# Delta rule links of 96 by 96, stages with semaphores of their own, and a later wait for weights in the route stage

## The chip, the cores and the metric

The kernel runs on one core of one Trainium2 chip. Its engines each follow a program of their own and meet by semaphores: TensorE (PE; PEld is its weight load), VectorE (DVE), ScalarE (ACT), GpSimd (POOL), and SyncE (SP), which here only issues DMAs. The metric is the time of one execution on the device in microseconds, lower is better.

## The reference

A language model's tower in float32 on 8 sequences of 512 tokens is computed, 128 wide: an embedding with four rounds of token attention; a layer with a projection, two delta rules with a feed forward between them; a mixture of 16 experts; a layer of three Mamba blocks beside an LSTM; and a second mixture of experts. The part that the change's matmuls belong to is the delta rule, one step for each token, for 8 heads of 64:

```python
def delta_rule(q, k, v, beta):
    def step(W, inp):
        qt, kt, vt, bt = inp
        wk = jnp.einsum('bhde,bhe->bhd', W, kt)
        v_new = bt * (vt - wk)
        W = W + jnp.einsum('bhd,bhe->bhde', v_new, kt)
        out = jnp.einsum('bhde,bhe->bhd', W, qt)
        return (W, out)
    ...
q, k = jax.nn.softmax(q, axis=-1), jax.nn.softmax(k, axis=-1)
beta = jax.nn.sigmoid(beta)
```

The route stage starts with two layer norms in a row and a router:

```python
h = layer_norm(x, ln_in_g, ln_in_b)
gate = jax.nn.softmax((h @ router_w + router_b) / TEMP, axis=-1)
```

## The kernel before

The program is a row of fifteen stages: setup, token attention, delta rule, mixture 1 route, mixture 1 expert, combine_ffn, three pairs of a mamba front and a mamba scan, closing route, mixture 2 expert and combine_store. Each stage opens its semaphores by name, writes one program for each engine inside a block (a barrier of all engines stands at its end), and then closes them. To close means that POOL clears each semaphore (line 34), all engines meet once more (line 35), and the names are given back, so that the next stage gets the same ones. The stages from setup to the last one have, in this order, 2, 52, 60, 50, 22, 16, 40, 27, 40, 27, 40, 27, 58, 23 and 3 names.

Who starts a stage: the token stage and both expert stages start with loads issued on SP. In the delta rule POOL sets `eps` and zeroes `XT` (lines 791, 792); ACT's first root waits for `eps`, DVE's `xh` (line 946) for ACT. Both combine stages start with gathers on POOL (line 1988). A mamba front starts on PE (line 1523). In a mamba scan PE spreads `bc`, ACT copies it to `mc_b_sb` and computes the decay (line 1683), POOL multiplies the rest of `dbu` (line 1662, two products), and DVE's scan (line 1765) needs decay and product. In the closing route ACT's copies of the LSTM rows (lines 2603, 2604) wait for a constant that POOL sets (line 2592), and its squares (line 2609) come behind them.

The delta rule works on 32 items of 128 tokens. For an item, DVE makes `A`, a strictly triangular 128 by 128 matrix for each of 8 heads, in blocks of 32. SP writes its four diagonal blocks out, POOL computes their inverses for four items at a time with column steps (lines 802, 806), and SP loads them into `XT`, whose other blocks stay zero (4 slots). PE's `links` (line 1092), in two halves of four heads, multiply `A` by `XT` into PSUM; ACT copies from it the blocks right of the diagonal into `nBT` (line 848): rows 0 to 32 i of columns 32 i to 32 (i + 1), for i = 1 to 3. `right_side` (L1101), three `block_row`s (L1114) and the products after them use it. PE works on several items in turns that are written out by hand: the scores of a new item stand beside the links of an older one. In the trace the turns are steady from about 330 to 600 us; from 640 to 712 us eight items are finished with no new ones behind them.

In the route stage SP issues twelve loads on the semaphore `w_in`; POOL sets two constants; ACT runs `root1` and `root2` (logarithm and exponential of variances that DVE computes from the residual `h`), `normal` (the normalised `x1h`), PE transposes it (line 2312), and ACT's `turned` (line 2123) scales it with the loaded gain and bias. ACT waits for the constants and for all of `w_in` ahead of its first root.

## Time and profile before

| | us |
|---|---|
| median of three executions | 2309.38 |
| lowest, highest | 2280.46, 2310.88 |
| the profiled execution | 2280.66 |
| its span in the trace | 2278.9 |

| engine | busy us | share of the span |
|---|---|---|
| PE | 1830.1 | 80% |
| PEld | 1177.0 | 52% |
| DVE | 1485.8 | 65% |
| ACT | 1081.8 | 47% |
| POOL | 1121.2 | 49% |

Busy time is the time in which the engine computes; clears and barriers are not counted. The shares are averages over stages with different limits. In a timeline a row is a run of like instructions: its start, its length, engine, line, what is written and read, how many, and in brackets how long the engine stood idle before and what ended this. By line, three durations are the shortest, the median and the longest.

### The profile page before, as it was taken

How to read it: one execution, taken by the hardware profiler on the slowest of the kernel's cores; microseconds unless marked ns; L12 is line 12 of the kernel's file. 1: busy time of each engine (PE TensorE's matmuls, PEld its weight loads, DVE VectorE, ACT ScalarE, POOL GpSimd, SP SyncE). 2: the span in 40 equal slices, each digit the busy share in tenths (PEclk: the TensorE clock that was granted, in tenths of full speed). 3: DMA queues.
4: the chain of work that ended last, by engine and by line, in shares of the span. 5: the costliest groups of instructions: out<-in, count | busy, mean ns of one | idle time of the engine just before them, and what ended most of it. 6: DMA issues, size and time to landing. Idle time of an engine off the chain costs nothing. (4 is left out here: it accounts for less than half of the span.)

```text
span 2278.9 us, 39789 instructions
## 1 busy us (share of the span) xinstructions
PE 1830.1 (80%) x13994; PEld 1177.0 (52%) x13994; DVE 1485.8 (65%) x2794; ACT 1081.8 (47%) x2732; POOL 1121.2 (49%) x1094
## 2 busy tenths in 40 slices
PE   7987799999975779666478776799985899975990
PEld 4544477777764569642122241466651566642550
DVE  4657877777522412146799968699967899954552
ACT  3662266666633324324666647355537555541110
POOL 4110746665560310140399951599941799934005
PEclk9997899999987579888599997699997899987995
DMA  8000111111210047410122200122200222202662
GB/s 299 5 1 10 45 31 36 35 30 36 51 39 8 25 134 222 121 27 18 32 85 80 82 29 2 57 84 75 78 17 2 77 75 77 73 17 76 195 180 67
DMA packets 196410, 149.85 MB, mean 66 GB/s; under 512 B 93378, under 2 KB 155545, under 8 KB 194696
## 3 DMA queue, kind: packets, MB, share of 16 engines
q1 hardware_dynamic: 191624, 138.68, 21.3%
q0 software_dynamic: 4608, 8.86, 1.3%
q8 instruction: 104, 1.70, 0.3%
q14 instruction: 74, 0.61, 0.1%
HBM read 108.86 MB, written 39.19 MB: 65 GB/s over the span
## 5 line engine op out<-in xcount | busy, mean ns | idle before, releaser
L1672 POOL TENSOR_TENSOR mc_hc<-mc_states,mc_c_sb 128x1024 f32<-128x1024 f32 x192 | 451.2, 2350 | 49.9 <-DVE mc_states L1765 35.8
L1765 DVE TENSOR_TENSOR_SCAN mc_states<-psum,mc_dbu 128x512 f32<-128x512 f32 x384 | 460.0, 1217 | 11.6 <-ACT psum L1683 5.3
L1803 PE MATMUL psum<-mc_hc,ident 128*128 128x512 f32 x768 | 423.5, 647 | 48.9 <-POOL mc_hc L1672 46.2
L1683 ACT ACTIVATE psum<-dt,a 128x508 f32<-128x508 f32 x384 | 261.3, 686 | 17.9 <-DVE mc_states L1765 16.6
L802 POOL TENSOR_TENSOR fw_tmp<-zeros 128x30 f32<-128x30 f32 (+14 forms) x240 | 123.8, 516 | 201.9 <-DMA zeros<-fw_blocks 183.7
L1662 POOL TENSOR_TENSOR mc_dbu<-dtu,mc_b_sb 128x384 f32<-128x384 f32 x192 | 191.2, 997 | 13.6 <-ACT mc_b_sb L1690 13.6
L1803 PEld LDWEIGHTS psum<-mc_hc,ident 128*128 128x128 f32 x768 | 123.3, 194 | 108.0 <-POOL mc_hc L1672 67.6
L840 ACT ACTIVATE fw_U<-psum 32x128 f32<-32x128 f32 x440 | 118.1, 268 | 96.4 <-PE psum L1101 48.7
L1751 DVE TENSOR_TENSOR mc_dbu<-psum,dtu 128x640 f32<-128x640 f32 x192 | 154.0, 802 | 8.4 <-PE psum L1783 8.3
L1690 ACT ACTIVATE mc_b_sb<-psum 128x192 f32<-128x192 f32 x192 | 63.5, 331 | 171.9 <-PE psum L1789 171.3
L806 POOL TENSOR_TENSOR zeros<-zeros,fw_tmp 128x30 f32<-128x30 f32 (+14 forms) x240 | 134.4, 560 | 18.8
L1988 POOL DMA_INDIRECT f_y<-slots_y,slots x32 | 31.2, 976 | 155.2 <-POOLq L35 146.0
L1988 POOL DMA_INDIRECT c_y<-slots_y,slots x32 | 30.3, 946 | 156.9 <-PEq L2009 147.5
L1311 POOL TENSOR_TENSOR dtu<-dt,u 128x1024 f32<-128x1024 f32 x12 | 28.1, 2342 | 152.5 <-DVE dt L1468 152.5
L1083 PE MATMUL psum<-fw_qkT 64*128 64x128 f32 x1024 | 79.2, 297 | 24.8 <-DVE fw_A L1012 24.0
L2437 ACT ACTIVATE e_up<-psum,e_b 128x256 f32<-128x256 f32 x128 | 56.8, 474 | 88.3 <-PE psum L2482 88.1
L1789 PE MATMUL psum<-bc,select 96*128 96x192 bf16 x192 | 49.3, 257 | 54.7 <-PEq L35 53.4
L1835 PEld LDWEIGHTS psum<-ls_parts,mc_half_ident 128*128 128x128 f32 x256 | 49.7, 198 | 73.1 <-DVE ls_parts L1757 56.0
L1083 PEld LDWEIGHTS psum<-fw_qkT 64*128 64x128 f32 x1024 | 66.2, 198 | 39.8 <-DVE fw_A L1012 26.7
L1821 PE MATMUL psum<-ls_hs,ls_whh 64*64 64x16 f32 x2048 | 85.7, 213 | 0.0
L2999 ACT ACTIVATE e_act<-psum 64x256 f32<-64x256 f32 x64 | 24.2, 378 | 129.2 <-PE psum L3044 129.2
L2447 DVE TENSOR_SCALAR e_xT<-psum,x_gb 128x256 f32<-128x256 f32 x32 | 17.4, 544 | 99.1 <-PE psum L2475 99.1
(440 smaller groups left out, 4180.3 us busy)
## 6 DMA issues: line engine op xcount, KB each, us to landing
mc_c_sb<-c_rows SPq DMA_DIRECT2D x192, 256.0 KB, 3.1
e_w<-in_L_ffn_ew SPq DMA_DIRECT2D x64, 256.0 KB, 3.1
slots_x<-zeros SPq DMA_DIRECT2D x12, 1024.0 KB, 14.6
e_x<-slots_x SPq DMA_DIRECT2D x96, 128.0 KB, 2.2
slots_y<-e_y SPq DMA_DIRECT2D x96, 128.0 KB, 1.9
e_w<-in_L_ffn_w SPq DMA_DIRECT2D x64, 128.0 KB, 2.2
fw_blocks<-fw_A SPq DMA_DIRECT2D x128, 32.0 KB, 1.7
zeros<-fw_blocks SPq DMA_DIRECT2D x8, 512.0 KB, 3.6
```

The costliest lines, as they stand in the source:

```text
L802: nc.gpsimd.tensor_tensor(part, z[:, u + 1:BLK, u:u + 1].to_broadcast([P, rows, u]), z[:, u:u + 1, 0:u].to_broadcast([P, rows, u]), ALU.mu ...
L806: nc.gpsimd.tensor_tensor(z[:, u + 1:BLK, 0:u], z[:, u + 1:BLK, 0:u], part, ALU.subtract).then_inc(s["subtracted"], 1)
L840: last = nc.scalar.activation(U[BLK * i:BLK * (i + 1), 2 * r:2 * r + 2, :], RU8[place(i, r), 2 * r:2 * r + 2, :], ACT.Copy)
L1083: last = nc.tensor.matmul(S[h % 2][:, h // 2, :], qkT[lo:lo + DH, 1, h // 2, :], qkT[lo:lo + DH, k, h // 2, :], start=True, stop=True)
L1662: nc.gpsimd.tensor_tensor(dbu[:, k % 2, :, SPLIT:GT], z["dtu"][:, :, c * GT + SPLIT:(c + 1) * GT], b_sb[:, k % 2, :].unsqueeze(1).to_broad ...
L1672: nc.gpsimd.tensor_tensor(hc[:, k % 2], states[:, k % 2], c_sb[:, k % AHEAD, :].unsqueeze(1).to_broadcast([P, HALVES, GT]), ALU.mult).then ...
L1683: nc.scalar.activation(decay4[:, f, :, 1:P], z["dt"][:, f, cols].rearrange("p (b t) -> p b t", b=GS)[:, :, 1:P], ACT.Exp, scale=z["a"][:, ...
L1690: nc.scalar.activation(b_sb[:, k % 2, :], rest_ps, ACT.Copy).then_inc(s["b_copied"], 1)
L1751: nc.vector.tensor_tensor(dbu[:, k % 2, :, 0:SPLIT], b_ps[k % 2][:, 0:SPLIT].unsqueeze(1).to_broadcast([P, HALVES, SPLIT]), z["dtu"][:, :, ...
L1765: nc.vector.tensor_tensor_scan(out=states[:, k % 2, f, :], data0=decay_ps[:, f, :], data1=dbu[:, k % 2, f, :], initial=0.0, op0=ALU.mult, ...
L1803: last = nc.tensor.matmul(y_ps[:, f, :], m.ident, hc[:, k % 2, f, :], start=(n == 0), stop=(n == NSTATE - 1), skip_group_check=True)
L1821: last = nc.tensor.matmul(step_ps[rows, q * BATCH:(q + 1) * BATCH], r["whh"][rows, q, rows], hs[rows, first_step + k, :], start=False, sto ...
```

## The change

Three edits. First, each opened stage gives its semaphores names with a number of their own, POOL still clears those of a stage behind its block, but the second barrier is gone and the names are given back only when the next stage closes. Two neighbouring stages so never share a semaphore. Second, `links` multiplies columns 0 to 96 of `A` by columns 32 to 128 of `XT`, which is all that the copies to `nBT` read. Third, in the route stage ACT's wait for `w_in` stands ahead of `turned(0)` and no longer ahead of `root1(0)`.

```diff
--- before.py
+++ after.py
@@ -24,17 +24,25 @@
     pass
 
 
+OPENED = []
+
+
 def open_semaphores(nc, names):
-    return {n: nc.alloc_semaphore(n) for n in names.split()}
+
+    OPENED.append(names)
+    return {n: nc.alloc_semaphore("%s_%d" % (n, len(OPENED))) for n in names.split()}
+
+
+RETIRED = []
 
 
 def close_semaphores(nc, sems):
 
+    while RETIRED:
+        nc.release_semaphore(RETIRED.pop())
     for s in sems.values():
         nc.gpsimd.sem_clear(s)
-    nc.all_engine_barrier()
-    for s in sems.values():
-        nc.release_semaphore(s)
+        RETIRED.append(s)
 
 
 def normalise_stats(nc, dve, psum, stats, moments, var_eps, s, count):
@@ -1089,7 +1097,7 @@
                     if half == 0:
                         pe.wait_ge(xt_in[j % SLOTS], 16 * NB * (j // SLOTS + 1))
                     for h in range(HH * half, HH * (half + 1)):
-                        last = nc.tensor.matmul(BT4[:, h % HH, :], A[:, j % LAG, h, :], XT[:, j % SLOTS, h, :], start=True, stop=True)
+                        last = nc.tensor.matmul(BT4[0:P - BLK, h % HH, BLK:P], A[:, j % LAG, h, 0:P - BLK], XT[:, j % SLOTS, h, BLK:P], start=True, stop=True)
                     last.then_inc(s["bt_mm"], 1)
 
                 def right_side(j):
@@ -2128,11 +2136,11 @@
 
                 nc.scalar.preload_act_table_set("natural_log_exp_and_others")
                 act.wait_ge(s["consts"], 1)
-                act.wait_ge(s["w_in"], 192)
                 root1(0)
                 root2(0)
                 root1(1)
                 normal(0)
+                act.wait_ge(s["w_in"], 192)
                 turned(0)
                 root1(2)
                 root2(1)
@@ -3092,6 +3100,8 @@
 
 
 def program(nc, io):
+    RETIRED.clear()
+    OPENED.clear()
     with ExitStack() as mem:
         m = Model()
         m.psum = mem.enter_context(nc.psum_tensor("psum", [P, 8, 512], FP32))
```

On POOL at the border from the delta rule to the route stage (the 60 clears are the rows of line 34, ISA) the order was this; `gather` is POOL's wait in a barrier for all other engines:

```order
525 L813 MEMSET fw_Y 128x32 [waits selected]
526 L746 UNCONDITIONAL_BRANCH
527 L34 ISA [waits barrier_Pool_Activation_PE_DVE_SP_gather]
528 L34 ISA x59
529 L2092 UNCONDITIONAL_BRANCH [waits barrier_Pool_Activation_PE_DVE_SP_gather]
530 L2094 MEMSET r_eps 128x1
531 L2095 MEMSET r_ones 128x128
532 L1979 DMA slots_x<-x1h,slots 8192x128 [waits slots_zeroed,xh_done,weights_done]
```

Now it is this:

```order
525 L821 MEMSET fw_Y 128x32 [waits selected_3]
526 L754 UNCONDITIONAL_BRANCH
527 L44 ISA [waits barrier_Pool_Activation_PE_DVE_SP_gather]
528 L44 ISA x59
529 L2100 UNCONDITIONAL_BRANCH
530 L2102 MEMSET r_eps 128x1
531 L2103 MEMSET r_ones 128x128
532 L1987 DMA slots_x<-x1h,slots 8192x128 [waits slots_zeroed,xh_done_4,rstd2_done_2]
```

The clears stand where they stood, and the wait of the second barrier behind them is gone.

On ACT at the start of the route stage stood:

```order
875 L2129 ACT_TABLE_LOAD
876 L2105 ACTIVATE r_log<-r_mom,r_eps 128x4 [waits mom_done,w_in,consts]
877 L2107 ACTIVATE r_r<-r_log 128x4 [waits ln1_done]
878 L2111 ACTIVATE r_log<-r_q,r_eps 128x4 [waits q_done]
879 L2113 ACTIVATE r_r<-r_log 128x4 [waits ln2_done]
880 L2105 ACTIVATE r_log<-r_mom,r_eps 128x4 [waits mom_done]
881 L2107 ACTIVATE r_r<-r_log 128x4 [waits ln1_done]
882 L2118 ACTIVATE x1h<-h,r_shift,r_rr 128x128 [waits shift_done]
883 L2118 ACTIVATE x1h<-h,r_shift,r_rr 128x128 x3
884 L2123 ACTIVATE x1T<-psum,x_gb 128x512 [waits xT_mm]
```

and now stands:

```order
875 L2137 ACT_TABLE_LOAD
876 L2113 ACTIVATE r_log<-r_mom,r_eps 128x4 [waits mom_done_4,consts_4]
877 L2115 ACTIVATE r_r<-r_log 128x4 [waits ln1_done_4]
878 L2119 ACTIVATE r_log<-r_q,r_eps 128x4 [waits q_done_4]
879 L2121 ACTIVATE r_r<-r_log 128x4 [waits ln2_done_4]
880 L2113 ACTIVATE r_log<-r_mom,r_eps 128x4 [waits mom_done_4]
881 L2115 ACTIVATE r_r<-r_log 128x4 [waits ln1_done_4]
882 L2126 ACTIVATE x1h<-h,r_shift,r_rr 128x128 [waits shift_done_4]
883 L2126 ACTIVATE x1h<-h,r_shift,r_rr 128x128 x3
884 L2131 ACTIVATE x1T<-psum,x_gb 128x512 [waits xT_mm_4,w_in_4]
```

The wait for `w_in` has moved from the first root to `turned(0)`, behind two roots of the first and one of the second group and `normal(0)`.

On PE in the delta rule, around the links of one item (line 1092), stood:

```order
326 L1068 MATMUL psum<-aw_beta,fw_hT 128x8 [waits v_done]
327 L1069 MATMUL psum<-aw_qkv,fw_hT 128x512
328 L1092 MATMUL psum<-fw_XT,fw_A 128x128 [waits xt_in0]
329 L1092 MATMUL psum<-fw_XT,fw_A 128x128 x3
330 L1083 MATMUL psum<-fw_qkT 128x128 [waits turned]
331 L1083 MATMUL psum<-fw_qkT 128x128 x7
332 L1052 MATMUL psum<-ident,fw_xh 128x128 [waits eb_done,xh_done]
333 L1092 MATMUL psum<-fw_XT,fw_A 128x128 [waits bt_done]
334 L1092 MATMUL psum<-fw_XT,fw_A 128x128 x3
335 L1083 MATMUL psum<-fw_qkT 128x128 [waits a_done]
```

and now stands:

```order
326 L1076 MATMUL psum<-aw_beta,fw_hT 128x8 [waits v_done_3]
327 L1077 MATMUL psum<-aw_qkv,fw_hT 128x512
328 L1100 MATMUL psum<-fw_XT,fw_A 96x96 [waits xt_in0_3]
329 L1100 MATMUL psum<-fw_XT,fw_A 96x96 x3
330 L1091 MATMUL psum<-fw_qkT 128x128 [waits turned_3]
331 L1091 MATMUL psum<-fw_qkT 128x128 x7
332 L1060 MATMUL psum<-ident,fw_xh 128x128 [waits eb_done_3,xh_done_3]
333 L1100 MATMUL psum<-fw_XT,fw_A 96x96 [waits bt_done_3]
334 L1100 MATMUL psum<-fw_XT,fw_A 96x96 x3
335 L1091 MATMUL psum<-fw_qkT 128x128 [waits a_done_3]
```

No row has moved; the eight links are 96 by 96.

## Rows read from the trace of the kernel before

**Rows 1.** The page: the span of the profiled execution.
```profile
span 2278.9 us, 39789 instructions
```

**Rows 2.** Instructions of line 34, all borders: durations in ns, first and last start.
```profile
L34 POOLq EVENT_SEMAPHORE_RANGE_CLEAR  x487: 44/44/48, 2.4 to 2278.6; - x163
```

**Rows 3.** Line 35, borders of setup stage (first row) and delta rule (others).
```profile
L35 POOLq EVENT_SEMAPHORE  x2: 17/17/17, 2.6 to 2.7; - x2
...
L35 POOLq EVENT_SEMAPHORE  x2: 17/17/17, 726.1 to 726.2; - x2
L35 SPq DRAIN  x1: 7/7/7, 721.5 to 721.5; - x1
```

**Rows 4.** Timeline at the border to the delta rule; last row: L946 by line.
```profile
168.99 3.51 POOL L792 MEMSET fw_XT<- 128x4096 f32 x1
...
170.97 1.61 DVE L946 TENSOR_SCALAR fw_xh<-aw_res,fw_mom,fw_rstd 128x128 f32<-128x128 f32 x1 [0.69 <-ACT fw_rstd L825]
...
172.72 0.45 PE L1052 MATMUL psum<-ident,fw_xh 128*128 128x128 f32 x1 [9.01 <-DVE fw_xh L946]
...
L946 DVE TENSOR_SCALAR fw_xh<-aw_res,fw_mom,fw_rstd x16: 312/338/1609, 171.0 to 340.5; 128x128 f32<-128x128 f32 x16
```

**Rows 5.** Timeline after the border from the delta rule to the route stage.
```profile
730.99 0.30 SPq L2090 DMA_DIRECT2D r_sb<-in_L_ffn_sb  x1
732.67 0.30 ACT L2105 ACTIVATE r_log<-r_mom,r_eps 128x4 f32<-128x4 f32 x1 [5.10 <-DMA r_sb<-in_L_ffn_sb]
...
736.38 1.09 PE L2312 MATMUL psum<-ident,x1h 128*128 128x128 f32 x4 [15.72 <-ACT x1h L2118]
```

**Rows 6.** Border to the first scan: its clears by line, then the timeline.
```profile
L34 POOLq EVENT_SEMAPHORE_RANGE_CLEAR  x40: 44/44/44, 1121.4 to 1124.5; - x40
...
1125.66 1.95 POOL L1662 TENSOR_TENSOR mc_dbu<-dtu,mc_b_sb 128x384 f32<-128x384 f32 x2 [4.65 <-ACT mc_b_sb L1690]
...
1128.49 2.34 DVE L1765 TENSOR_TENSOR_SCAN mc_states<-psum,mc_dbu 128x512 f32<-128x512 f32 x2 [2.11 <-ACT psum L1683]
```

**Rows 7.** Timeline after the border to the closing route.
```profile
2006.65 0.20 POOL L2592 MEMSET cl_ones<- 128x128 f32 x1
...
2012.30 0.60 ACT L2609 ACTIVATE cl_sq<-psum 128x512 f32<-128x512 f32 x1 [0.22 <-PE psum L2861]
```

**Rows 8.** Timelines: first work in combine_ffn, and in the second mamba front.
```profile
956.63 0.99 POOL L1988 DMA_INDIRECT f_y<-slots_y,slots  x1 [145.96 <-POOLq L35]
...
1345.42 0.79 PE L1523 MATMUL psum<-mwo,y 128*128 128x128 f32 x3 [3.58 <-PEq L35]
```

**Rows 9.** Windows: start:end, length, busy, clock; first row all instructions, others L1092 alone.
```profile
330.00:440.00 110.00, 106.59 (x1540) 81.76 (x1540) 80.12 (x155) 72.09 (x247) 62.02 (x109) 1.00 0.15 32
...
440.00:600.00 160.00, 22.18 (x168) 21.27 (x168) 1.00 0.19 41
600.00:640.00 40.00, 7.72 (x48) 6.66 (x48) 0.90 0.15 39
640.00:712.00 72.00, 23.91 (x128) 20.40 (x128) 0.84 0.11 22
sum 426.00, PE 76.12 PEld 69.40; mean PE 19.03 PEld 17.35
```

**Rows 10.** Weight loads by line, 407 to 417 us; one half of links in the timeline.
```profile
L1101 PEld LDWEIGHTS psum<-fw_vb,fw_XT x64: 106/110/110, 414.4 to 415.3; 128*32 128x32 f32 x64
...
L1092 PEld LDWEIGHTS psum<-fw_XT,fw_A x16: 190/192/247, 406.8 to 412.0; 128*128 128x128 f32 x16
...
406.92 1.06 PE L1092 MATMUL psum<-fw_XT,fw_A 128*128 128x128 f32 x8
```

**Rows 11.** Timeline of one steady turn.
```profile
408.50 0.45 ACT L884 ACTIVATE fw_xfT<-psum,aw_ffn_gb 128x128 f32<-128x128 f32 x1
...
409.00 1.16 PE L1143 MATMUL psum<-fw_xfT,aw_w 128*128 128x128 f32 x8
```

**Rows 12.** Timeline where the links wait for a transfer.
```profile
640.26 2.05 PE L1092 MATMUL psum<-fw_XT,fw_A 128*128 128x128 f32 x8 [5.13 <-DMA fw_XT<-fw_inverses]
```

## The prediction

> **What bounds the kernel now.** I read the page first. The profiled execution took 2280.66 us, 1.76 more than its span [rows 1]; all sums below are made against it. The runs shown have their median at 2309.38, because two of the three lie near 2310 and one at 2280.46; what parts these 1.3% no view says, so I carry the difference sum over to the median unchanged. No single engine is the bound: the bound is each stage's own chain, so I went to the three places that the diff touches.
>
> First, the borders. Line 34, the clearing of semaphores on POOL, has 487 instructions of 44 ns between 2.4 and 2278.6 us [rows 2], in fifteen borders of 2 to 60. Between the last instruction of a stage and the first of the next every engine stands: at the border behind the delta rule SP drained for line 35's barrier at 721.5 and POOL's last event came at 726.2, so 60 clears took about 4.75 us; at the setup border, with 2 clears, line 34 began at 2.4 and the event came at 2.7, some 0.37 us [rows 2, 3]. From the two, a border costs 0.22 + 0.0755 n us for n names. Over all, 15 x 0.22 + 487 x 0.0755 = **40.1 us** in which four engines stand for the fifth.
>
> Second, the wait on the weights in the route stage: ACT's first root ran at 732.67, when the last of twelve loads, issued at 730.99, had landed (releaser: DMA r_sb), and PE's first transpose waited for it until 736.38 [rows 5]. Third, the links of the delta rule: 256 matmuls in two passes each, 512 records, PE busy 76.12 us [rows 9].
>
> **The change: borders.** The clears stay on POOL; what goes is that others wait for them. POOL's own first work moves only from after the barrier to right after its clears: at the border of 60 its last clear and the release lie some 0.25 us apart (the 0.22 above), and that is all POOL gains. So a border is worth 0.22 + 0.0755 n where another engine starts the chain, and 0.25 where POOL does. One by one, by who starts the chain in the code and in the timeline:
> - Setup to token (2): SP's loads start it: **0.4**.
> - Token to delta (52 names, 4.15 at most): POOL. Its memset of fw_XT ran 168.99 to 172.50, behind the clears. DVE's xh at 170.97 took 1.61 us where the median of its like is 338 ns, and ended at 172.58, with the memset; PE's first transpose followed at 172.72 [rows 4]. ACT's first root waits for POOL's eps too. After: eps and memset come 0.25 earlier, xh is ready to issue at about 169.3 and again ends with the memset: **0.25**. Were xh not held by it, it would end at 169.7: 2.9. These are the ends.
> The Trainium skill ("SBUF — State Buffer", section "SBUF: two separate sides") states that VectorE and GpSimd share one port pair as an exclusive lock: the second one blocks for the whole instruction. By it the gain is 0.25, and the trace agrees with its 1.61 us; without the lock it would be 2.9. The sum does not need this rule; the row alone gives it.
> - Delta to route (60): 4.75, and the moved wait, below.
> - Route to expert (50): SP's loads of slots and weights start it. 4.0.
> - Expert to combine_ffn (22): POOL, whose gather is the first work at 956.63 [rows 8]: 0.25.
> - combine_ffn to front (16): 1.4.
> - Front to scan (3 x 40, up to 3.24 each): the first scan ran at 1128.49 on ACT's decay; POOL's dbu product, two of 0.98 us, began at 1125.66 [rows 6]. After, the others come 3.2 earlier, to 1125.2, but POOL has its clears until 1124.5 [rows 6] and its first product ends at 1125.6. The scan goes from 1128.49 to about 1125.7: 2.8 to 2.9 each, **8.6** for three.
> - Scan to front (2 x 27): PE starts it straight from the barrier (1345.42, releaser L35) [rows 8]: 2.25 each, 4.5.
> - Scan to closing (27, up to 2.25): ACT's copies of the lstm rows wait for POOL's cl_ones (2006.65) [rows 7], which gains 0.25, and for its table load, which gains 2.25; PE's product for L2609 (2012.30) gains 2.2. Between 0.25 and 2.25 I take **1.5**.
> - Closing to expert (58): 4.6, SP's loads. Expert to store (23): POOL's gathers, 0.25. End: 0.25.
> Sum: 0.4 + 0.25 + 4.75 + 4.0 + 0.25 + 1.4 + 8.6 + 4.5 + 1.5 + 4.6 + 0.25 + 0.25 = **30.8**, of the 40.1 that go. The rest is eaten by POOL, which is late next at five kinds of border.
>
> **The moved wait.** Nothing that root1, root2 and normal read comes by these loads. After, SP issues its loads 4.7 earlier, the last lands at about 727.9, and the chain has no weight in it: but ACT needs POOL's consts, which come after the 60 clears, at about 726.3. From the first root to PE's transpose it is 736.38 - 732.67 = 3.7 us [rows 5], so the transpose comes at 730.0. It gains 6.3 in all, 4.75 of it the border's, **1.55** the wait's own. Behind the moved wait ACT holds only `turned(0)`, which needs the transposes of 730.0 anyhow; the loads have landed 2 us before. Without that cover the wait would cost up to 1.55 again.
>
> **The links.** A weight load of 32 columns takes 110 ns, one of 128 takes 192 [rows 10]: 27 ns for 32 columns. The 8 records of a half run in 1.06 us, 275 ns the last: one each 112 ns, and a quarter of this is 28 ns. Both rows give the same price: 28 ns a record at clock 1.00, 0.22 us a half, up to twice that at the lower clock.
> In the whole stage that is a quarter of 76.12, **19 us, if PE alone were the bound**. It isn't: from 330 to 440 us PE is busy for 106.59 of 110 [rows 9], but ACT's xfT (408.50, 0.45 long) ends 50 ns before PE's L1143 at 409.00 [rows 11], and ACT's copies follow at other places of the turn. PE reaches these points earlier and waits there; A turn takes 15.2 us (168 records in 160 us [rows 9], 16 a turn) and would give 0.44; I take 0.1 to 0.14 of it as an estimate, for the 14 turns from 330 to about 550 us: **1.7**. The turns after it end in a wait of 5.13 us for the DMA of fw_XT [rows 12], behind POOL's inverses; what PE saves there (of 22.18 and 7.72) is given back, 0 gained. From 640 us PE drains eight items, 128 records of 23.91 us in all, clock 0.84 [rows 9]. Off 16 last records (0.37 each) 18 us are pitch, a quarter of it 4.5, and the last records are 0.04 shorter: 5.1. Some of it may be lost on the next XT transfer: I take **4.3**. Links: **6.0**, between 0 (nothing is cheaper, or ACT holds all) and 19.
>
> **Sum.** 30.8 + 1.55 + 6.0 = 38.4 us. 2280.66 - 38.4 = 2242; on the median, 2309.38 - 38.4 = **2271**.
>
> **The rivals.**
> (A) POOL's clears are hidden after all, and PE is the bound of the delta rule: 40.1 + 1.55 + 19 = 61, to 2249 (2220 beside the profiled one). For it: four engines stand at each border, and PE is busy 97% of the steady turns. Against: rows 4, 6 and 8, where POOL itself is the start, and rows 12.
> (B) The borders give half. The barrier had a use: engines that pass through it have time in which their next instructions come in, and starting at once they would stand 1 us at each of 13 borders. Against: at the setup border, 0.37 us long, its barrier gave them no such time either. 30.8 - 13 + 1.55 + 3 = 22: 2287.
> (C) The 96 by 96 matmuls are no cheaper or wholly covered by ACT: -32.4, 2277.
> (D) Slower. TensorE's clock stood at 1.00 (2.4 GHz) from 330 to 600 us while PE was busy for 97% of the time, and at 0.90 and 0.84 in the stretches with waits [rows 9]. Shorter links put gaps into every steady turn. If the clock falls to the drain's 0.84 over these 270 us, with PE the bound there, it costs 270 x (1/0.84 - 1) = 51 us, while the links give nothing: 2309.38 - 32.4 + 51 = 2328. It decides where it costs more than 32.4, from a mean clock of 0.89 down. Against: the new gaps are some 0.3 us in a turn of 15.2, which leaves PE 95% busy. The Trainium skill ("TensorE: Matmul & The Clock Gate", section "Part 1: The HAM clock gate (the "warmup" mystery)") has the granted clock follow how busy PE is kept; the rows bear the direction out, and whether 95% suffices no row here shows.
> (E) The change does not start the engines earlier, since the barrier at the end of each Block remains and waits for POOL. POOL reaches this one without clears pending, except where a stage is short; none is. Covered by (B).
>
> **How the numbers follow.** Forecast 0.62 (2271), A 0.10 (2249), B 0.17 (2287), C 0.07 (2277), D 0.04 (2328). The runs come in two groups 29 us apart, and the median of the next ones may fall in the lower: each case then is 2242, 2220, 2258, 2248, 2299. I give that 0.4. The range, 8 in 10: **2236 to 2286**; it leaves out A in the lower group (0.04), B in the upper (0.10) and most of D. Two per cent, about what a measurement of this kernel can tell from no change, is 46 us: faster lies below 2263. The forecast in the lower group (0.25), A in either (0.10), B and C in the lower (0.10) make 0.45; where the runs before fall in that group too, the gain is 1.7% and no more, so I say 0.41. Slower by 2% is D with more than its price, 0.02; the rest, 0.57, is within 2%.
>
> **What would show it.** In the trace after: line 34's successors stand at the start of each stage on POOL while the others have begun; line 35 is gone. DVE's xh takes longer, some 3 us, ending with the memset of fw_XT. ACT's first root of the route runs at the consts, not at a DMA, and PE's first transpose 3.7 us later. The first scan of each layer is released by POOL's L1662. The links' records are 28 ns closer, their PE time near 58 us, the wait behind fw_XT at 640 grows from 5.13 us to about 7, and the granted clock stays at 1.00 in the steady turns. The border parts are wrong if an engine's first instruction comes over 0.3 us after the last one's barrier event; the links' part is wrong if the steady turns lose more than 0.2 us each.

## The result and the profile after

| | median us | lowest to highest | executions |
|---|---|---|---|
| before | 2305.06 | 2279.2 to 2381.76 | 10 |
| after | 2244.96 | 2241.99 to 2253.64 | 10 |

The kernel is faster. The ratio is 0.9786, with a 95% interval of 0.9743 to 0.9829 (here and below a ratio leaves the longest executions out): 49 us. Whether the gain is above 2%, for which the prediction gave 0.41, stays open. The two medians lie 60 us apart, the two lowest times 37. The forecast was 38 us, and its range of 2236 to 2286 holds the measured median. The changed kernel lies in a band of 12 us where the kernel before spreads over 100, and that is the second half of this result: see the experiments.

The profiled execution of the changed kernel took 2250.43 us. In its trace every line number of a stage is 8 higher. Its page begins (against [rows 1]):

```profile
span 2248.6 us, 39625 instructions
```

The clears by line, in place of [rows 2]: they are all there and as long, and no row of the barrier of [rows 3] is left behind them.

```profile
L44 POOLq EVENT_SEMAPHORE_RANGE_CLEAR  x487: 44/44/48, 2.4 to 2248.6; - x163
```

The start of the delta rule, in place of [rows 4]. POOL began its memset behind the clears, DVE its xh 0.72 us later, and both ended at 175.6 to 175.7; PE came behind them:

```profile
172.09 3.51 POOL L800 MEMSET fw_XT<- 128x4096 f32 x1
...
172.81 2.88 DVE L954 TENSOR_SCALAR fw_xh<-aw_res,fw_mom,fw_rstd 128x128 f32<-128x128 f32 x1 [3.12 <-ACT fw_rstd L833]
...
175.83 0.45 PE L1060 MATMUL psum<-ident,fw_xh 128*128 128x128 f32 x1 [8.76 <-DVE fw_xh L954]
```

The route stage, in place of [rows 5]. The last load is issued at 723.39, ACT's first root goes at POOL's constant 0.12 us later and no longer at a DMA, PE's transpose comes 3.71 us behind it:

```profile
723.39 0.30 SPq L2098 DMA_DIRECT2D r_sb<-in_L_ffn_sb  x1
723.51 0.30 ACT L2113 ACTIVATE r_log<-r_mom,r_eps 128x4 f32<-128x4 f32 x1 [3.52 <-POOL r_ones L2103]
...
727.22 1.09 PE L2320 MATMUL psum<-ident,x1h 128*128 128x128 f32 x4 [9.34 <-ACT x1h L2126]
```

The first scan, in place of [rows 6]: it now has POOL's product as its releaser, where it was ACT's decay.

```profile
1110.62 1.96 POOL L1670 TENSOR_TENSOR mc_dbu<-dtu,mc_b_sb 128x384 f32<-128x384 f32 x2 [3.35 <-remote]
1111.71 2.34 DVE L1773 TENSOR_TENSOR_SCAN mc_states<-psum,mc_dbu 128x512 f32<-128x512 f32 x2 [2.43 <-POOL mc_dbu L1670]
```

The closing route, in place of [rows 7], from a stage start at 1978.61 (before: 2004.27): the constant comes behind the clears, and L2617 (2609 before) 7.00 us from the start where it was 8.03.

```profile
1981.03 0.20 POOL L2600 MEMSET cl_ones<- 128x128 f32 x1
...
1985.61 0.60 ACT L2617 ACTIVATE cl_sq<-psum 128x512 f32<-128x512 f32 x1
```

The first gather of combine_ffn and the first work of the second mamba front, in place of [rows 8]:

```profile
943.94 0.99 POOL L1996 DMA_INDIRECT f_y<-slots_y,slots  x1 [142.38 <-issue]
...
1326.50 0.68 PE L1531 MATMUL psum<-mwo,y 128*128 128x128 f32 x4 [1.42 <-PEq L1651]
...
1329.53 0.69 DVE L1422 BATCH_NORM_STATS2 mf_stats<-psum 128x6 f32<-128x128 f32 x3 [3.71 <-PE psum L1532]
```

The second front holds something that I had not costed. Of before, DVE's first statistics there stood at

```profile
1350.08 0.89 DVE L1414 BATCH_NORM_STATS2 mf_stats<-psum 128x6 f32<-128x128 f32 x4 [7.50 <-PE psum L1524]
```

which is 7.05 us behind the first clear (1343.03). After, it is 3.25 us (1329.53 - 1326.28): 3.8 us gained where the barrier had lasted 2.3. PE's first four transposes take 0.68 us in the row above and 1.00 in [rows 8]. TensorE's clock was still at 1.00 in the barrier (1343.03 to 1345.40) and fell at 1345.6, 0.2 us behind PE's first transpose; after, it first fell at 1336.2, 9.9 us into the stage (mean of the stage's first 20 us: 0.83 before, 0.91 after).

The links by windows, in place of [rows 9]; the stage is some us earlier at its end, so the bounds are:

```profile
440.00:596.00 156.00, 18.49 (x176) 17.98 (x176) 1.00 0.18 39
596.00:637.00 41.00, 6.58 (x48) 5.68 (x48) 0.92 0.17 41
637.00:712.00 75.00, 18.68 (x128) 15.67 (x128) 0.86 0.12 25
sum 426.00, PE 60.64 PEld 55.57; mean PE 15.16 PEld 13.89
```

One record's weight load and matmul in a steady turn, in place of [rows 10], 165 and 248 ns where they were 192 and 275, 27 less each:

```profile
L1100 PEld LDWEIGHTS psum<-fw_XT,fw_A x16: 163/165/219, 409.7 to 414.7; 128*96 128x96 f32 x16
L1100 PE MATMUL psum<-fw_XT,fw_A x16: 246/248/248, 409.8 to 414.8; 128*96 128x96 f32 x16
```

And the links that wait for the transfer, in place of [rows 12], 2.97 us now; [rows 11] have their like at 411.41 and 411.91, with the same 50 ns between ACT and PE.

```profile
641.32 0.93 PE L1100 MATMUL psum<-fw_XT,fw_A 128*96 128x96 f32 x4 [2.97 <-DMA fw_XT<-fw_inverses]
```

### The profile page after: what moved, and what is told of

Same layout as the page of the kernel before. It is cut to its first block and busy times, and to the rows that moved or that the text cites. A ratio compares the mean times of both kernels' runs of the same rounds, so it can differ in the third digit from the quotient of the medians.

```text
span 2248.6 us, 39625 instructions
## 1 busy us (share of the span) xinstructions
PE 1827.2 (81%) x13994; PEld 1167.2 (52%) x13994; DVE 1487.8 (66%) x2794; ACT 1082.3 (48%) x2732; POOL 1120.1 (50%) x1094
## 5 line engine op out<-in xcount | busy, mean ns | idle before, releaser
L1680 POOL TENSOR_TENSOR mc_hc<-mc_states,mc_c_sb 128x1024 f32<-128x1024 f32 x192 | 451.2, 2350 | 49.8 <-DVE mc_states L1773 30.2
L814 POOL TENSOR_TENSOR zeros<-zeros,fw_tmp 128x30 f32<-128x30 f32 (+14 forms) x240 | 132.3, 551 | 18.8
L1319 POOL TENSOR_TENSOR dtu<-dt,u 128x1024 f32<-128x1024 f32 x12 | 28.1, 2340 | 153.8 <-DVE dt L1476 153.8
L2455 DVE TENSOR_SCALAR e_xT<-psum,x_gb 128x256 f32<-128x256 f32 x32 | 17.4, 544 | 95.1 <-PE psum L2483 95.1
```

What stands on the lines that cost most here:

```text
L814: nc.gpsimd.tensor_tensor(z[:, u + 1:BLK, 0:u], z[:, u + 1:BLK, 0:u], part, ALU.subtract).then_inc(s["subtracted"], 1)
L1680: nc.gpsimd.tensor_tensor(hc[:, k % 2], states[:, k % 2], c_sb[:, k % AHEAD, :].unsqueeze(1).to_broadcast([P, HALVES, GT]), ALU.mult).then ...
```

## The experiments

The table gives the length of each stage, from the first clear ahead of it to the first clear behind it, in us. Its columns are the forecast for the border ahead of the stage (for the delta rule the links too), then the profiled executions with second barriers (eight traces), and those without (four; the kernel with one barrier put back counts up to the closing route). A stage that is lengthened by something told below, or that the kernel's own edit touches, is left out. The 87.9 of the route stage still has the early wait.

| stage | forecast | with barriers | without |
|---|---|---|---|
| delta rule | -6.25 | 552.7 to 556.5 (128 links), 548.4 (96) | 555.4 (128), 550.3 and 551.2 (96) |
| route | -6.3 | 92.3 to 96.8 | 87.9, 88.5, 90.3, 94.3 |
| expert 1 | -4.0 | 136.4 to 137.8 | 132.3 to 133.3 |
| combine_ffn | -0.25 | 80.0 to 80.9 | 80.0 to 80.8 |
| front 1 | -1.4 | 87.0 to 89.7 | 86.3 to 87.0 |
| scan 1 | -2.85 | 221.5 | 218.5 |
| front 2, front 3 | -2.25 each | 88.8 to 90.1 | 84.9, 84.7 |
| scan 2 and scan 3 together | -5.7 | 479.8 to 485.6 | 482.7 |
| closing route | -1.5 | 82.7 to 83.7 | 83.4 |
| expert 2 | -4.6 | 141.4 to 143.3 | 137.5 to 137.8 |

**A second look at the kernel before** (unchanged).

> The kernel before, a second profile. It shows how far two executions of one program part from each other, stage by stage. If the scans' and the token stage's lengths in the two traces of before and after (token stage +3.35 us, third scan +5.4 us against a border that should give -1.5 to -2.9) are scatter, this profile parts from the first one by some us in the same stages, and by less than 0.3 us in the delta rule and the route stage. If they belong to the change, all stages agree within 0.5 us.

It took 2283.73 us. Token stage 162.59 (162.63 in the first trace), closing route 83.32 (83.33), but the second scan 248.48 (245.56), and its sum with the third 485.6 (482.7). The token stage was 166.6 in the traces of two other kernels that do not touch it (links alone, wait alone), so its +3.35 is scatter. The delta rule (554.7 us, 556.5 in the first trace) and the route stage (95.3, 96.3) part by 1.8 and 1.0 us, where I had expected less than 0.3. The scatter of the scans has a cause, below.

**The borders alone.** The edits to open_semaphores and close_semaphores of the diff, nothing else.

> Only the semaphores with names of their own and the missing second barrier; 128 by 128 links, and ACT waits for the weights ahead of its first root. My sum: -30.8 us. Rival A (clears are hidden everywhere): -40. Rival B (engines that start at once stand for their instructions): -18. In the trace the delta rule stage is 0.25 shorter, the route stage 4.75 shorter with ACT's first root still released by the DMA of r_sb, the expert stage 4.0 shorter. If the runs near 2310 of before come with the second barrier, they are absent here; if they come with the chip, they are here as well, some 30 us above the others.

2252.53 us (2249.76 to 2255.98, 4 executions), 0.9858 (0.9794 to 0.9923) of the kernel before: -32 us by the ratio, -28 by the lowest times (2277.79). That fits 30.8, but the interval runs from -18 to -47 and by itself excludes neither rival. The traces do more. Behind the token stage this trace is 28.5 and 31.7 us shorter than the two traces of the kernel before. Rival A would have combine_ffn 1.9 us shorter, and it is as long as before. Rival B would have the first scan stage 1.0 us longer than forecast, and it is 218.5 for 221.5, -3.0 for -2.85. The expert stage was 133.33 against 136.4 to 137.8. The route stage's 87.9 lies 4.4 to 8.9 below its like, where I had 4.75, with ACT's first root still released by the DMA; its end scatters by some us in all kernels. No execution lay near 2310 or above, while 4 of the 13 beside it of the kernel before did.

**The links alone.** The edit of the line in `links`.

> Only the 96 by 96 links. My estimate: -6 us, all in the delta rule stage, of which some 1.7 in the steady turns up to 550 us and 4.3 in the drain behind 640 us; rival: PE is the bound and it gives 19; other rival: covered by ACT, or no cheaper, 0. The records are 28 ns closer. If the upper group of runs of before comes with the barriers, it is here too.

2279.93 us (2267.86 to 2382.04, 10 executions), 0.9955 (0.9919 to 0.9991): -10 us, with an interval from -2 to -18. The traces tell it closer. By line, over the stage:

```profile
L1092 PEld LDWEIGHTS psum<-fw_XT,fw_A x512: 159/165/286, 288.2 to 706.0; 128*96 128x96 f32 x171
L1092 PE MATMUL psum<-fw_XT,fw_A x512: 245/248/477, 288.7 to 706.0; 128*96 128x96 f32 x171
```

From PE's first transpose of the stage to the last output product, eight traces with 128 links gave 543.7 to 547.5 us (mean 546.1), four with 96 gave 539.5 to 542.6 (mean 541.4): **-4.7**. Cut at the records of the links: between the first and the 369th, 340.2 to 338.7 (-1.5; I had 1.7), from the 385th to the end, 79.65 to 76.5 (-3.2; I had 4.3). The second part is clear of the scatter (79.2 to 80.0 with 128 links, 76.1 to 77.2 with 96); the first isn't, since the traces with 128 links run from 338.7 to 341.4. Nineteen and nothing are both out. This kernel has the long executions, one of 2382 and one of 2304 in ten.

**The wait alone.**

```diff
                 act.wait_ge(s["consts"], 1)
-                act.wait_ge(s["w_in"], 192)
                 root1(0)
 ...
                 normal(0)
+                act.wait_ge(s["w_in"], 192)
                 turned(0)
```

> Only ACT's wait for the weights moved to turned(0); both barriers stand. ACT's first root runs at about 727.6 (table load and the moments) and no longer at 732.67, PE's first transpose comes at about 731.4, and turned(0) waits for the last load, at about 732.7 where it was 737.5: -4.8 us in the route stage, which is more than the 1.55 that it gives where the loads come 4.75 us earlier. Rival: the twelve loads take longer beside the engines' work, or something behind turned(0) is the bound, and it gives less than 2.

2279.47 us, one execution. The route stage took 91.46 us against 92.3 to 96.8, and PE's first transpose came 11.2 us from its start (721.67) where it was 14.9: -3.7. I had expected -4.8 for the stage. ACT's first root moved to where I put it, but the transpose was 1.5 us later than that, and its releaser is the DMA:

```profile
727.96 0.30 ACT L2105 ACTIVATE r_log<-r_mom,r_eps 128x4 f32<-128x4 f32 x1 [0.17 <-DVE r_mom L2170]
...
732.91 1.09 PE L2312 MATMUL psum<-ident,x1h 128*128 128x128 f32 x4 [12.02 <-DMA r_sb<-in_L_ffn_sb]
```

PE waits for the same twelve loads itself ahead of its first transpose, which I had overlooked. Beside the missing barrier it costs nothing, since the loads land earlier than x1h is there.

**Where the clears may stand.**

```diff
 def close_semaphores(nc, sems):
     while RETIRED:
         nc.release_semaphore(RETIRED.pop())
-    for s in sems.values():
-        nc.gpsimd.sem_clear(s)
-        RETIRED.append(s)
+    RETIRED.extend(sems.values())
+
+def clear_retired(nc):
+    for s in RETIRED:
+        nc.gpsimd.sem_clear(s)
```

with `clear_retired` called in each stage's POOL program behind its first instructions (constants, gathers, the first two products of a scan).

> The changed kernel with the clears of a closed stage moved into POOL's idle time of the next stage, behind its first instructions. POOL's own starts then come 3.7 us earlier in the delta rule, its consts in the route stage 4.2 earlier (3.3 of it count, the table load is next), its gathers in the two combine stages 1.6 each, in the closing route 1.0, in the scans some 0.3 each: -12 us against the changed kernel, to about 2233. Rival: POOL's start is covered by the next one in line and it gives less than 4.

2230.52 us (2225.39 to 2241.68), 0.979 (0.9751 to 0.9828); its profiled execution took 2229.2 where the changed kernel's took 2250.43. The start of the delta rule, whose stage begins 0.1 us ahead of the first row:

```profile
164.12 0.87 DVE L928 BATCH_NORM_STATS2 fw_stats<-aw_res 128x6 f32<-128x128 f32 x4 [0.60 <-PEq L171]
...
166.09 1.62 DVE L961 TENSOR_SCALAR fw_xh<-aw_res,fw_mom,fw_rstd 128x128 f32<-128x128 f32 x1 [0.69 <-ACT fw_rstd L840]
...
167.86 0.45 PE L1067 MATMUL psum<-ident,fw_xh 128*128 128x128 f32 x1 [5.07 <-DVE fw_xh L961]
```

PE's first transpose is 3.8 us from the start of the stage, 7.5 in the changed kernel. Behind the token stage, whose length scatters, the two traces part by 16.9 us (2063.4 against 2080.3), where I had expected 12. So POOL was late next at the borders, as the forecast said, and clears at this place cost some 17 us more. The times alone do not show it: the two kernels were timed in different sessions, and their ratios to the kernel before are alike (0.979 and 0.9786), since in the first session that kernel had more executions near 2310.

**The memset.** The changed kernel with fw_XT zeroed by two transfers from a tile of zeros in place of POOL's memset.

> The changed kernel without POOL's memset of fw_XT (3.51 us); two transfers from a tile of zeros write it. One look at the start of the delta rule. If the memset holds DVE's first xh, it takes 0.34 us where it took 2.88, and PE's first transpose comes 2.5 us earlier from the start of the stage; if xh was long for another reason (its first use, the eps), it stays at 1 to 3 us.

```profile
172.97 0.35 DVE L955 TENSOR_SCALAR fw_xh<-aw_res,fw_mom,fw_rstd 128x128 f32<-128x128 f32 x1 [3.12 <-ACT fw_rstd L834]
...
173.46 0.45 PE L1061 MATMUL psum<-ident,fw_xh 128*128 128x128 f32 x1 [6.23 <-DVE fw_xh L955]
```

It took 2246.98 us, one execution. xh took 0.35 us where it took 2.88, and PE's transpose came 5.0 us from the stage's start in place of 7.5 (7.7 before: 2.8 less, where the prediction had 2.9 for an xh that nothing holds). The memset held it. The Trainium skill ("SBUF — State Buffer", section "SBUF: two separate sides") has VectorE and GpSimd share one port pair as an exclusive lock; the trace agrees for this tensor_scalar. The first four batch-norm statistics were not held: they took 0.87 us where they started with the memset (before at 168.99, late clears at 164.12) and 0.87 us where they ran ahead of it (after, at 168.40).

**The clock.** The scans differ from trace to trace. The second scan of the changed kernel by windows (busy of PE, PEld, DVE, ACT, POOL, then the granted clock):

```profile
1411.00:1421.00 10.00, 7.27 (x53) 5.42 (x53) 6.75 (x13) 6.55 (x18) 4.97 (x4) 0.50 0.37 107
1421.00:1431.00 10.00, 10.00 (x52) 6.39 (x52) 6.30 (x9) 3.02 (x10) 6.88 (x5) 0.50 0.27 78
1431.00:1441.00 10.00, 10.00 (x55) 6.05 (x55) 6.27 (x10) 3.86 (x12) 5.07 (x3) 0.62 0.15 43
1441.00:1451.00 10.00, 10.00 (x86) 6.57 (x85) 9.24 (x14) 5.00 (x17) 8.60 (x7) 1.00 0.26 73
```

Here, and in all traces up to this point, the second and third scan start at 0.50 and rise to 1.00 once, 27 us from the start in this one, 34 in this kernel's third, 19 to 43 in the other kernels. A turn lasts 6.3 us at 0.50 and 3.3 us at 1.00. The length of the stage follows the rise: with second barriers it is 237.1 to 237.2 us where the clock rises at 19, 242.5 to 242.6 at 30 to 31, 245.4 to 245.6 at 36 to 37, and 248.5 at 43. So I tried to carry the clock over, in the kernel before, with ten matmuls more at the end of the second and third front.

```diff
                 step_in(3, 0)
                 step_in(3, 1)
+                if not first:
+                    pe.wait_ge(s["conv_done"], GROUPS)
+                    for k in range(8):
+                        nc.tensor.matmul(in_ps[0], z["w"][:, 0:P], m.xT[:, 3, :], start=True, stop=True)
+                    pe.wait_ge(s["dt_done"], GROUPS)
+                    for k in range(2):
+                        nc.tensor.matmul(in_ps[0], z["w"][:, 0:P], m.xT[:, 3, :], start=True, stop=True)
```

> The kernel before with idle TensorE time filled: in the second and third mamba front PE has nothing to do for some 14 us ahead of the scan, and here it runs ten more 128x512 matmuls there (their result is not used; the computation is unchanged). Both barriers, the 128 links and the early wait stay. Theory: the executions of before part from each other (2278 to 2387 us, mean clock 0.886 to 0.841) because TensorE's clock is at 0.50 when the second and third scan begin and rises at different turns; a turn takes 6.3 us at 0.50 and 3.3 us at 1.00. Then the scan stages come to 225 to 232 each from 237 to 248, the median falls by 30 us or more to some 2260, and no execution lies above 2290. Rival: the spread comes with the second barrier or from outside the chip; then it stays, with executions above 2300, and the time is that of before.

2312.49 us (2269.27 to 2393.41), 0.9993 (0.9963 to 1.0023) of before. The expectation failed in all its numbers: the scans took 245.55 and 237.10, and 4 of 12 executions lay above 2375. The windows around the border (1430.57) show the clock up at the front's end; it fell in the barrier, at 1433.1, and came back 34 us later.

```profile
1424.00:1430.00 6.00, 2.69 (x6) 0.68 (x4) 3.38 (x3) 0.00 (x0) 2.34 (x1) 1.00 0.00 0
1430.00:1436.00 6.00, 2.12 (x21) 1.56 (x21) 1.44 (x4) 1.75 (x5) 1.51 (x2) 0.76 0.20 43
1436.00:1442.00 6.00, 3.86 (x31) 3.04 (x29) 4.19 (x7) 3.88 (x11) 2.12 (x2) 0.50 0.71 138
```

> The same kernel as the one with idle TensorE time filled in the fronts, for a second profile. Five of its twelve executions lay near 2380 us with a mean clock of 0.847, so this one may catch such an execution. Theory of the clock: one stretch of some 200 us then stands at 0.50 that stands at 1.00 in the other profiles, and the stage it lies in is some 100 us longer, the others the same within 5 us. Rival: the 100 us are spread over all stages, or come as waits for DMAs.

2288.81 us, not a long one. (Of the first twelve executions four were long, not five.) Its third scan took 248.5 us and its second 237.0, the other way round than in the first trace of this kernel.

**A long execution.**

> The kernel before, a third profile, one execution. Seven of 31 executions of it lay near 2385. If it catches one, it shows where the 100 us are: by the theory of the clock in one stretch at 0.50. If not, it should agree with the other two within 5 us in each stage.

This one took 2360.53 us, mean clock 0.851. All its stages but one lie in the range of the other seven traces with barriers or within 0.9 us of it: the second expert stage took 215.38 us where they took 141.4 to 143.3 with the barrier ahead of it. Its windows (10 us each; the clock is the third number from the end), first of the kernel before in the undisturbed profile:

```profile
2087.60:2097.60 10.00, 2.22 (x7) 1.10 (x8) 0.85 (x2) 0.00 (x0) 0.00 (x0) 0.50 0.35 105
2117.60:2127.60 10.00, 10.00 (x52) 5.91 (x50) 5.38 (x15) 1.89 (x5) 0.00 (x0) 1.00 0.68 196
2177.60:2187.60 10.00, 10.00 (x52) 5.84 (x51) 5.38 (x15) 1.85 (x5) 0.00 (x0) 1.00 0.66 194
```

then of this execution:

```profile
2093.90:2103.90 10.00, 2.07 (x6) 1.10 (x7) 0.85 (x2) 0.00 (x0) 0.00 (x0) 0.50 0.36 105
2123.90:2133.90 10.00, 10.00 (x28) 5.34 (x28) 3.23 (x9) 1.13 (x3) 0.00 (x0) 0.50 0.37 113
2183.90:2193.90 10.00, 10.00 (x29) 5.38 (x28) 2.28 (x7) 1.13 (x3) 0.00 (x0) 0.50 0.35 106
2243.90:2253.90 10.00, 10.00 (x29) 5.20 (x28) 3.23 (x9) 0.76 (x2) 0.00 (x0) 0.50 0.34 106
2273.90:2283.90 10.00, 10.00 (x51) 5.91 (x50) 5.39 (x15) 1.89 (x5) 0.00 (x0) 1.00 0.68 193
```

The clock stayed at 0.50 for the first 175 us of the stage, and a turn of the loop is 3.66 us in place of 2.01; ACT's e_act in this execution,

```profile
2203.00 0.38 ACT L2999 ACTIVATE e_act<-psum 64x256 f32<-64x256 f32 x1 [3.29 <-PE psum L3044]
...
2206.66 0.38 ACT L2999 ACTIVATE e_act<-psum 64x256 f32<-64x256 f32 x1 [3.29 <-PE psum L3044]
```

and in the other:

```profile
2142.97 0.38 ACT L2999 ACTIVATE e_act<-psum 64x256 f32<-64x256 f32 x1 [1.64 <-PE psum L3044]
...
2144.98 0.38 ACT L2999 ACTIVATE e_act<-psum 64x256 f32<-64x256 f32 x1 [1.64 <-PE psum L3044]
```

Over the whole stage 1.65 us more a turn, for 64 turns, is 105 us: that is the distance of 2385 from 2280. The mean clocks fit: executions of the kernel before at 2272 to 2290 us had 0.879 to 0.888, those at 2378 to 2390 had 0.840 to 0.843. PE's records fill all of each window from the second on, in both. The clock did not fall at the border: it was at 0.50 from 2084.6 here and from 2076.1 in the other trace, 9 and 11.5 us ahead of the first clear (2093.90 and 2087.60). What differs is when it rose: at 2268.9 here, at 2100.0 there.

**One barrier put back.** The changed kernel, with

```diff
 def close_semaphores(nc, sems, meet=False):
 ...
+    if meet:
+        nc.all_engine_barrier()
```

and `meet=True` at the closing route's end alone.

> The changed kernel with the second barrier back at one border alone, from the closing route to the second expert stage (58 clears). Price by rows: 4.6 us, so 2250. A profile of the kernel before caught an execution of 2360 us, and its second expert stage ran at clock 0.50 for 160 us, 73 us longer than in the others; none of 25 executions without second barriers was above 2260, and of those of the kernel before about one in five was above 2360. If it is the start of the expert stage behind the 4.7 us of standing that lets the clock stay low, some of these twelve lie 70 to 110 us above the rest. If what comes ahead decides (the scans and the route), all lie within 15 us of each other.

Six executions: 2238.7, 2280.6, 2350.3, 2355.7, 2357.0, 2362.2. The profiled one had an expert stage of 245.95 us, at 0.50 to its end:

```profile
2060.30:2070.30 10.00, 1.49 (x5) 0.76 (x6) 0.49 (x2) 0.00 (x0) 0.00 (x0) 0.50 0.30 89
2150.30:2160.30 10.00, 10.00 (x30) 5.42 (x28) 2.68 (x8) 1.13 (x3) 0.00 (x0) 0.50 0.40 118
2290.30:2300.30 10.00, 10.00 (x29) 5.41 (x28) 2.99 (x8) 1.13 (x3) 0.00 (x0) 0.50 0.13 39
```

The other stages were within 6.5 us of the changed kernel's. The clock was at 0.50 from 2051.3, 9 us ahead of the first clear, as in the changed kernel (from 2053.0, first clear 2062.00), where it rose at 2070.1. The shortest execution, 2238.7, shows that the 4.6 us of the barrier are not what it costs. The changed kernel itself was not timed beside these six, which ran on another chip than the other experiments; the kernel before on that chip had 3 long executions of 17, no more than elsewhere.

**One barrier taken out.** The kernel before without that one barrier.

> The kernel before with that one second barrier taken out and all others left in. Price by rows: -4.6 us, so 2275 beside 2280. If the start of the second expert stage decides whether the clock stays at 0.50, no execution lies near 2385 while the kernel before beside it has some. If what comes ahead decides, it has them as before has.

2279.36 us (2273.11 to 2376.4), 0.9984 (0.9965 to 1.0003): its 4.6 us can't be told from nothing. One of 12 was long, of the kernel before beside it 3 of 17 above 2350. These two shares can't be told apart, so in the kernel before it is not shown that this one barrier matters; one long execution came without it. Counted over all: 14 of 65 timed executions of the kernel before were above 2340, 0 of 25 of the kernels without any second barrier (highest 2255.98).

**A kernel faster than both.** Late clears, no memset, the filled fronts, and seven 128x256 matmuls of filling in the first two turns of the second and third scan:

```diff
                     if lstm:
                         lstm_step(k)
+                    fill({0: 3, 1: 2}.get(k, 0))
 ...
+                    fill({0: 1, 1: 1}.get(k, 0))
```

> The changed kernel with the clears in POOL's idle time, without the memset of fw_XT, and with idle TensorE time filled in the second and third front and in the first two turns of the second and third scan (results not used; the computation is unchanged). Filling the fronts alone did not carry the clock over the scan's first turns. If it now stays at 1.00, turns of 6.3 us at the start of both scans become 3.3: -12 us for each, and with the memset's 2.5 the time is 2204. If the clock falls to 0.50 all the same, it is 2228.

2213.42 us (2209.53 to 2218.27), 0.9683 (0.9658 to 0.9709) of the kernel before, mean clock 0.909; I had expected 2204. The second scan's first windows (the stage starts at 1404.1):

```profile
1402.00:1408.00 6.00, 4.24 (x32) 2.33 (x30) 1.73 (x6) 3.43 (x9) 3.63 (x3) 1.00 0.34 79
1408.00:1414.00 6.00, 6.00 (x58) 4.50 (x58) 6.00 (x9) 3.89 (x13) 3.68 (x3) 1.00 0.35 107
1414.00:1420.00 6.00, 6.00 (x55) 3.94 (x54) 6.00 (x11) 3.04 (x10) 6.00 (x4) 1.00 0.46 107
```

From the first DVE scan to the last it is 220.07 and 219.58 us in the two stages; with the late clears alone 229.38 and 231.83. That is -9 and -12, where I had expected -12 each. Ahead of the second scan the clock rose in the front, at 1394.1, and stayed at 1.00 through the border and the scan. From the kernel with filled fronts alone this one differs by the missing barriers, the late clears and the fill in the turns (and by the links, the wait and the memset), and no run parts these. The memset's 2.5 us did not show here: the delta rule stage is as long as with the late clears alone (546.4 us in both).

## Why the forecast was right, and where not

- **Borders, 30.8.** Alone they gave 28 to 32. POOL was late next where I had it: at the delta rule (0.25 forecast; the memset held xh for 2.88 us), at the combine stage, and as the releaser of the first scan.
- **Single borders.** Scan 1: -3.0 for -2.85. Expert stages: -4.7 for -4.0 and -4.5 for -4.6. Route: PE's transpose came 8.56 us from the stage's start, 14.93 before: -6.4 for -6.3; the stage as a whole, whose end scatters, fell by 4 us in the mean (95.1 to 91.0). Fronts 2 and 3: -4.6 and -5.0 for -2.25 each. The barrier is half of it; behind it PE's rows are shorter, since the clock falls later. Scans 2 and 3 together: -0.4 for -5.7, since in both the clock rises late. (Both from the mean of the six traces with barriers and unfilled fronts.) The four together: -10.0 for -10.2, and that they cancel is luck, since neither part had the clock in it.
- **Closing route, 1.5.** This step failed: its start came 1.0 us earlier, its end not at all. It went between; whether to the clock (0.72 in 1990.6 to 1996.6 us after) or to the scatters on POOL stays open.
- **The wait, 1.55.** Right in size. That ACT alone waited for the loads was wrong; PE did too.
- **Links, 6.0.** 4.7: the steady turns gave 1.5 for 1.7, not clear of the scatter, and the 0.1 to 0.14 us a turn behind the 1.7 rested on no row; the drain gave 3.2 in place of 4.3. PE's time in the links is 60.64 us, where I had some 58. The wait for the transfer at 640 us did not grow to 7: it is 2.97. It lay between 2.1 and 5.1 in five traces with 128 links, so [rows 12] is one case of a wait that scatters.
- **The median.** This is the step that failed most. "I carry the difference sum over to the median unchanged" took the distance of 2310 and 2280 for something outside the change. For the executions of 2350 and more it is the granted clock in the second expert stage, as two traces show. No trace caught one near 2310; its mean clock (0.871 at 2312.55) says that the clock has a part, and not in which stage. Neither group is seen in the 25 executions without second barriers. The forecast of 2271 was 26 us too high. The lowest times differ by 37 us for my 38, and the case of the lower group, 2242, is 3 us from the measured median.
- **Rivals A and B.** By the number alone, A's 2249 is as near as that. The traces exclude it: xh ended with the memset, combine_ffn gained nothing like 1.9 us, and the links gave 4.7 and not 19. B's 1 us at each border isn't there: the first records of the engines that start a stage come 0.05 to 0.22 us behind the block's barrier.
- **Rival D** asked for the clock in the wrong place: in the steady turns of the delta rule it stayed at 1.00 (330 to 440 us, PE busy for 105.17 of 110). The clock did decide, in favour of the change. The Trainium skill ("TensorE: Matmul & The Clock Gate", section "Part 1: The HAM clock gate (the "warmup" mystery)") has the clock follow how busy TensorE is kept. The kernel with filled turns agrees with it (1.00 from the scan's first turn, where it was 0.50). The expert loop does not: PE's records fill 10.00 of 10 us at 0.50 as at 1.00, and here the measurement decides, with the caution that the ends of PE's records are modelled.

What stays open: how the barrier ahead of the second expert stage brings the low clock about. In every trace the clock is at 0.50 some 9 us or more ahead of this border; the question is when it rises. With the barrier put back alone it rose late in four or five of six executions; the kernel before, with that barrier and all others, has one long execution in five, and one in twelve was long without it.

## What to carry to other kernels

Where the same program has executions some per cent apart on one core, set the mean clock of each beside its time before anything is costed, and look for the loop that can run at either level. A barrier costs its own length and what the clock loses behind it: price the first work behind it at the lower level. A barrier that waits for one engine's housekeeping is worth only what the next engine in line lets through, so move the housekeeping into that engine's idle time as well.

## What was not expected of the hardware

- In the changed kernel, one barrier of 4.6 us put back ahead of a loop of 64 turns gave 2350 to 2362 us in four of six executions, where the changed kernel lies at 2242 to 2254; the profiled one ran the loop at 3.66 instead of 2.01 us a turn; without any second barrier none of 25 did this.
- Behind a barrier of 2.2 us, after a scan at 1.00, TensorE's mean clock was 0.83 in the first 20 us of the stage, and 0.91 without the barrier.
- POOL's memset of 128x4096 stretched a 128x128 tensor_scalar on DVE from 0.34 to 2.88 us, and not the statistics that started with it.
- The first record of an engine comes 0.05 to 0.22 us behind a border even when nothing but the block's barrier stands there (ACT L2137 at 718.71, first clear at 718.66; PE L1531 at 1326.50, first clear at 1326.28).
